# Two of eight tanh inputs made on GpSimd in SBUF, and TensorE's builds reordered, in an additive attention

**Trace summary.** One profiled execution on the slowest core, in us unless ns is written; L12 is line 12 of the kernel. 1 busy time (PEld: TensorE's weight loads), 2 busy tenths in 40 slices (PEclk: granted clock), 3 DMA queues, 4 the chain that ended last, 5 costly groups with the idle time before them and its releaser, 6 DMA issues.

```text
span 320.0 us, 6995 instructions
## 1 busy us (share of the span) xinstructions
PE 278.8 (87%) x2848; PEld 156.4 (49%) x2848; DVE 201.8 (63%) x626; ACT 150.7 (47%) x233; POOL 69.3 (22%) x82
## 2 busy tenths in 40 slices
PE   0488998889999889989988799899999999989990
PEld 0136655667866333334333234465555555554660
DVE  0048887956786766775878960445663656856676
ACT  1014111034634822324332258978888899685510
POOL 8717346113432700010010110000100010220055
PEclk9999999999999999999999959999999999999998
DMA  7999700000000000000100100100000000000001
GB/s 213 320 275 243 189 0 2 2 2 3 5 3 0 2 0 0 2 0 1 14 7 2 18 1 3 13 8 2 2 10 11 2 3 3 0 2 0 2 13 37
DMA packets 10435, 11.33 MB, mean 35 GB/s; under 512 B 8170, under 2 KB 8429, under 8 KB 10147
## 3 DMA queue, kind: packets, MB, share of 16 engines
q1 hardware_dynamic: 9168, 8.06, 10.5%
q10 hardware_dynamic: 803, 2.38, 2.2%
q0 software_dynamic: 432, 0.45, 0.9%
HBM read 10.65 MB, written 0.69 MB: 35 GB/s over the span
## 4 chain that ended last, share of the span: by engine, by line
PE 55%; DVE 22%; ACT 11%; issue 7%; DMA 3%; POOL 1%; ACTq 1%; POOLq 0%; DVEq 0%
PE ps L227 50%; ACT SP_ L504 6%; DMA xP<-in_patches_dram 3%; DVE mx L722 2%; DVE up_sb L899 2%; DVE up_sb L904 2%; PE ps L1481 1%; DVE mx L721 1%; DVE stat L580 1%; DVE mT L941 1%; ACT SP_ L438 1%; DVE yrec L748 1%; DVE mv L586 1%; ACT LQ_ L529 1%; DVE ast L938 1%
## 5 line engine op out<-in xcount | busy, mean ns | idle before, releaser
L504 ACT ACTIVATE SP_<-ps 128x1152 f32<-128x1152 f32 x64 | 68.7, 1129 | 14.5 <-PE ps L227 14.5
L301 POOL TENSOR_TENSOR rstd<-rstd,mhalf 96x4 f32<-96x4 f32 (+1 forms) x17 | 20.3, 1193 | 193.9 <-DVE rstd L591 193.7
L227 PE MATMUL ps<-TA,w 64*128 64x384 f32 (+1 forms) x240 | 54.7, 527 | 4.1 <-DVE up_sb L899 2.0
L453 ACT ACTIVATE up_sb<-ps 128x384 f32<-128x384 f32 (+1 forms) x44 | 21.5, 491 | 49.0 <-PE ps L227 48.3
L227 PE MATMUL ps<-RH,LQ_ 102*128 102x384 bf16 x192 | 40.2, 339 | 1.1 <-ACT SP_ L504 0.6
L227 PE MATMUL ps<-SP_,c 128*32 128x192 f32 x768 | 38.8, 336 | 1.5 <-DVE mT L941 0.6
L227 PEld LDWEIGHTS ps<-TA,w 64*128 64x128 f32 (+1 forms) x240 | 20.0, 182 | 22.3 <-issue 6.9
L227 PEld LDWEIGHTS ps<-SP_,c 128*32 128x32 f32 x768 | 22.9, 111 | 15.9 <-issue 11.9
L227 PEld LDWEIGHTS ps<-RH,LQ_ 102*128 102x128 bf16 x192 | 16.9, 101 | 18.5 <-ACT SP_ L504 9.3
L227 PE MATMUL ps<-up_sb,c 128*64 128x192 f32 (+1 forms) x176 | 24.0, 352 | 2.1 <-DVE up_sb L904 2.0
L904 DVE TENSOR_TENSOR up_sb<-up_sb,ps 128x384 f32<-128x384 f32 (+1 forms) x33 | 18.3, 554 | 10.9 <-PE ps L227 5.6
(11 more groups left out here) (241 smaller groups left out, 444.6 us busy)
## 6 DMA issues: line engine op xcount, KB each, us to landing
LQ_<-in_rep_dram SPq DMA_DIRECT2D x8, 576.0 KB, 20.0
w<-in_w_dram ACTq DMA_DIRECT2D x1, 1345.5 KB, 12.9
c<-in_c_dram SPq DMA_DIRECT2D x1, 1181.0 KB, 18.0
xP<-in_patches_dram SPq DMA_DIRECT2D x3, 256.0 KB, 4.1
xP<-in_patches_dram ACTq DMA_DIRECT2D x3, 256.0 KB, 7.9
out_dram<-Y SPq DMA_DIRECT2D x8, 48.0 KB, 1.7
sel<-in_sel_dram POOLq DMA_DIRECT2D x1, 352.0 KB, 7.4
qrows<-qp SPq DMA_DIRECT2D x8, 36.0 KB, 2.0
```

The lines of the kernel that those rows point to most:

```text
L227: return nc.tensor.matmul(out_, lhsT, rhs, start=start, stop=stop, **k)
L301: nc.gpsimd.tensor_tensor(part, part, mhalf[:, 0:tiles], ALU.pow).then_inc(S["rstd"], 1)
L453: nc.scalar.activation(silu[0:rows, m % 2, :], ps[0:rows, 3 * (m % 2), 0:CW], ACT.Silu).then_inc(S["silu"], 1)
L504: nc.scalar.activation(TH[:, r % 4, :, :], ps[:, 3 * (r % 2):3 * (r % 2) + 3, 0:CW], ACT.Tanh).then_inc(S["tanh"], 1)
```

**Starting point.**

| | before |
|---|---|
| time, median of 3 runs | 321.09 us (320.75 to 321.84) |
| profiled execution, its own time | 321.78 us |
| span of the profile | 320.0 us |
| TensorE (PE) busy | 278.8 us, 87% |
| VectorE (DVE) busy | 201.8 us, 63% |
| ScalarE (ACT) busy | 150.7 us, 47% |
| GpSimd (POOL) busy | 69.3 us, 22% |
| mean granted TensorE clock | 0.986 of full |

**Reference program.**

```python
def _L1_attn_ref(inputs, Wt, Wx, bh, Wa, ba):
    q = jnp.einsum('bld,du->blu', inputs, Wt)          # 8 x 192 x 32
    k = jnp.einsum('bld,ud->blu', inputs, Wx)
    beta = jnp.tanh(q[:, :, None, :] + k[:, None, :, :] + bh)   # 8 x 192 x 192 x 32
    alpha = jnp.einsum('bqku,u->bqk', beta, Wa[:, 0]) + ba[0]
    a = jax.nn.softmax(alpha, axis=-1)
    c_r = jnp.einsum('bqk,bkd->bqd', a, inputs)
    return c_r
```

**Modification.** Rounds 6 and 7 of each image from image 1 on are no longer built by TensorE. GpSimd adds f32 keys and f32 queries in SBUF, into two buffers that the first mixture has left free, and the tanh reads them there. For it the keys are made on 128 partitions (not 96), and TensorE multiplies the queries a second time in a layout of 4 queries x 32 units on the partitions, which VectorE copies to SBUF. The first two builds of an image are issued during the image before, and rounds 2 and 3 are built ahead of `values`. In the norm of the last stage, two transposes come before the last contraction. A maximum of the softmax goes to PSUM.

```diff
+POOL_ROUNDS = (6, 7)
+BUILT = [(b, r) for b in range(B) for r in range(RND) if b == 0 or r not in POOL_ROUNDS]
-                  ("wt", U), ("wx", 3 * U), ("wr", NE)):
+                  ("wt", U), ("wx", 4 * U), ("wr", NE)):
...
+            def tanh_inputs(b):
+
+                if b == 1:
+                    pool.wait_ge(S["ymT_mm"], PAIRS)
+                    pool.wait_ge(S["kp"], 2)
+                else:
+                    pool.wait_ge(S["pt2"], b - 1)
+                pool.wait_ge(S["kb"], b // 2 + 1)
+                pool.wait_ge(S["qs"], b // 2 + 1)
+                for k, r in enumerate(POOL_ROUNDS):
+                    if b > 1:
+                        pool.wait_ge(S["tanh"], (b - 1) * RND + r + 1)
+                    shape = [128, 3, 2, N]
+                    queries = qs[:, b * 2 * NCH:(b + 1) * 2 * NCH].rearrange("p (s j r) -> p j s r", s=2, j=3)[:, :, :, r]
+                    nc.gpsimd.tensor_tensor(pool_sums[k].rearrange("p j (s n) -> p j s n", s=2),
+                                            kb[:, b * N:(b + 1) * N].unsqueeze(1).unsqueeze(1).to_broadcast(shape),
+                                            queries.unsqueeze(3).to_broadcast(shape), ALU.add).then_inc(S["pool_sum"], 1)
+
+            for b in range(1, B):
+                tanh_inputs(b)
+                if b in (3, 6, 7):
+                    inv_root("z4", (3, 6, 7).index(b), rstd)
...
-                    act.wait_ge(S["bld_mm"], b * RND + (r + 1))
+                    if (b, r) in BUILT:
+                        n = BUILT.index((b, r))
+                        act.wait_ge(S["bld_mm"], n + 1)
+                        src = ps[:, 3 * (n % 2):3 * (n % 2) + 3, 0:CW]
+                    else:
+                        k = POOL_ROUNDS.index(r)
+                        act.wait_ge(S["pool_sum"], len(POOL_ROUNDS) * (b - 1) + k + 1)
+                        src = pool_sums[k]
                     after(act, "al_mm", b * RND // 2 + r // 2 - 1)
-                    nc.scalar.activation(TH[:, r % 4, :, :], ps[:, 3 * (r % 2):3 * (r % 2) + 3, 0:CW],
-                                         ACT.Tanh).then_inc(S["tanh"], 1)
+                    nc.scalar.activation(TH[:, r % 4, :, :], src, ACT.Tanh).then_inc(S["tanh"], 1)
...
+                    V_.tensor_copy(qs[:, c0 * CW // IB:(c0 + 1) * CW // IB], ps[:, 7, 4 * U:4 * U + CW // IB]).then_inc(S["qs"], 1)
...
-                    last = mm(bank(7, P, 4, U)[:, t, :], TB[:, a:a + P], w("wt"))
+                    mm(bank(7, P, 4, U)[:, t, :], TB[:, a:a + P], w("wt"))
+                for i in range(IB):
+                    last = mm(ps[U * i:U * i + U, 7, 4 * U:4 * U + CW // IB], w("wt"),
+                              TB[:, c0 * CW + i:(c0 + 1) * CW:IB], skip_group_check=True)
                 last.then_inc(S["q_mm"], 1)
...
-                after(pe, "tanh", b * RND + (r - 1))
+                n = BUILT.index((b, r))
+                if n > 1:
+                    pe.wait_ge(S["tanh"], BUILT[n - 2][0] * RND + BUILT[n - 2][1] + 1)
...
+            def opening(b):
+
                 if b % 2 == 0:
                     pe.wait_ge(S["kp"], b // 2 + 1)
-                if b % 2 == 0:
                     pe.wait_ge(S[f"ld_q{b // 2}"], 64)
-                for r in range(0, RND, 2):
-                    build(b, r)
-                    build(b, r + 1)
-                    if r:
-                        contract(b, r - 2)
-                    elif later:
-                        contract(b - 1, RND - 2)
...
+                build(b, 0)
+                build(b, 1)
+
+            def image(b):
+
+                if b:
+                    contract(b - 1, RND - 2)
+                build(b, 2)
+                build(b, 3)
+                if b > 1:
+                    values(b - 2)
+                if b:
+                    build(b, 4)
+                contract(b, 0)
...
+                build(b, 5)
+                contract(b, 2)
...
+                else:
+                    if b < B - 1:
+                        opening(b + 1)
+                    contract(b, 4)
...
+                    keys_first(b - 1)
+
+            opening(0)
             for b in range(B):
                 image(b)
...
-            contract(B - 1, RND - 2)
+            pe.wait_ge(S["tanh"], (B - 1) * RND + 6)
             last_transposes(0)
             last_transposes(1)
+            contract(B - 1, RND - 2)
```

More of the change, by code:

```diff
@@ L101, in early_fusion @@
             "dn_mm", "ym", "ymT_mm", "h2",
-            "z3", "aT_mm", "aT", "q_mm", "q_read", "k_mm", "qp", "kb", "kp", "bld_mm", "tanh", "al_mm", "amax", "aexp", "pn",
+            "z3", "aT_mm", "aT", "q_mm", "q_read", "k_mm", "qp", "qs", "kb", "kp", "pool_sum", "bld_mm", "tanh", "al_mm", "amax", "aexp", "pn",
             "pt2_mm", "pt2", "c_mm", "h3",
@@ L181, in early_fusion @@
         qr = sb("qr", [P, NT, U])
-        kb = xP[0:3 * U, 0:3, :].rearrange("p k n -> p (k n)")
+        flat = xP[:, :, :].rearrange("p k n -> p (k n)")
+        kb = flat[:, 0:TOK]
+        kr = flat[0:3 * U, TOK + TOK // 2:TOK + TOK // 2 + CW]
+        qs = flat[:, TOK + TOK // 2 + CW:TOK + TOK // 2 + CW + TOK // IB]
+        up_flat = up_sb[:, :, :, :].rearrange("p a b n -> p (a b n)")
+        pool_sums = [x.rearrange("p (j n) -> p j n", j=3) for x in (up_flat[:, 0:3 * CW], up_flat[:, 3 * CW:6 * CW])]
         khi = xP[0:3 * U, 3:5, :].rearrange("p k n -> p (k n)").bitcast(BF16)[:, 0:TOK]
@@ L336, in _ @@
                 inv_root("z3", g, rstd)
-            for g in range(PAIRS - 1):
-                inv_root("z4", g, rstd)
+            def tanh_inputs(b):
[18 more added lines that the diff above has]
+                    inv_root("z4", (3, 6, 7).index(b), rstd)
             def with_beta(t, n):
@@ L488, in biased_keys @@
                 act.wait_ge(S["k_mm"], c0 + 1)
-                nc.scalar.activation(kb[:, c0 * CW:(c0 + 1) * CW], bank(7, 3 * U, CW), ACT.Identity,
-                                     bias=c("bh")[0:3 * U]).then_inc(S["kb"], 1)
+                nc.scalar.activation(kb[:, c0 * CW:(c0 + 1) * CW], bank(7, 128, CW), ACT.Identity,
+                                     bias=c("bh")).then_inc(S["kb"], 1)
             for g in range(1, PAIRS):
@@ L870, in key_part @@
                     dve.wait_ge(S["kb"], c0 + 1)
-                    marked(V_.tensor_copy(khi[:, cols], kb[:, cols]))
+                    marked(V_.tensor_copy(khi[:, cols], kb[0:3 * U, cols]))
                 if part == 1:
@@ L875, in key_part @@
                 if part == 2:
-                    marked(V_.tensor_tensor(kb[:, cols], kb[:, cols], khi[:, cols], ALU.subtract))
+                    marked(V_.tensor_tensor(kr, kb[0:3 * U, cols], khi[:, cols], ALU.subtract))
                 if part == 3:
-                    marked(V_.tensor_copy(khi[:, cols], kb[:, cols]))
+                    marked(V_.tensor_copy(khi[:, cols], kr))
                 if part == 4:
@@ L882, in key_part @@
                 if part == 5:
-                    V_.tensor_tensor(RH[2 * U:3 * U, images, 0, :], pair(kb[2 * U:3 * U]), pair(khi[2 * U:3 * U]), ALU.subtract)
+                    V_.tensor_tensor(RH[2 * U:3 * U, images, 0, :], kr[2 * U:3 * U].rearrange("p (b n) -> p b n", b=2), pair(khi[2 * U:3 * U]), ALU.subtract)
                 if part == 6:
-                    V_.tensor_tensor(RH[2 * U:3 * U, images, 1, :], pair(kb[2 * U:3 * U]), pair(khi[2 * U:3 * U]), ALU.subtract
+                    V_.tensor_tensor(RH[2 * U:3 * U, images, 1, :], kr[2 * U:3 * U].rearrange("p (b n) -> p b n", b=2), pair(khi[2 * U:3 * U]), ALU.subtract
                                      ).then_inc(S["kp"], 1)
@@ L937, in shift_rows @@
                 dve.wait_ge(S["al_mm"], (b + 1) * RND // 2)
-                link(V_.tensor_reduce(ast[:, :, 0], bank(6, 128, 2, N), axis=X, op=ALU.max))
-                link(V_.tensor_scalar(ast[:, :, 1], ast[:, :, 0], c("ba"), None, ALU.add))
+                top = ps[:, 6, 2 * N:2 * N + 2]
+                link(V_.tensor_reduce(top, bank(6, 128, 2, N), axis=X, op=ALU.max))
+                link(V_.tensor_scalar(ast[:, :, 1], top, c("ba"), None, ALU.add))
                 for k in range(2):
@@ L1409, in attention_keys @@
                 pe.wait_ge(S["aT"], c0 + 1)
-                mm(bank(7, 3 * U, CW), w("wx"), TB[:, c0 * CW:(c0 + 1) * CW]).then_inc(S["k_mm"], 1)
+                mm(bank(7, 128, CW), w("wx"), TB[:, c0 * CW:(c0 + 1) * CW]).then_inc(S["k_mm"], 1)
             def attention_products(c0):
@@ L1453, in build @@
             def build(b, r):
-                after(pe, "tanh", b * RND + (r - 1))
+                n = BUILT.index((b, r))
+                if n > 1:
+                    pe.wait_ge(S["tanh"], BUILT[n - 2][0] * RND + BUILT[n - 2][1] + 1)
                 for j in range(3):
-                    last = mm(ps[:, 3 * (r % 2) + j, 0:CW],
+                    last = mm(ps[:, 3 * (n % 2) + j, 0:CW],
                               LQ[:, bass.ds(b, 1), RND * j + r, :].rearrange("p o q -> p (o q)"),
```

(49 more changed lines are left out.)

**Estimate beforehand.** TensorE was taken to pace the images, until relief of two builds brought it level with ScalarE. Minus 7.4 us (images), minus 0.3 us (transposes) and plus 1 us (added work) made about minus 6.7 us: 314.3 us, range 311.5 to 318.

**Effect.** New time over old: 0.9899, so faster.

The changed kernel took 318.54 us (median of 17 runs, 317.23 to 325.69) against 321.84 us of the kernel before on the same chips (17 runs). The ratio is 0.9899, 95% interval 0.9875 to 0.9923, so about 3.25 us are gained. Runs more than 1.5% slower than the fastest of the same kernel are left out of the ratio. 318.54 us lies outside the forecast range of 311.5 to 318, and the gain is a little under half of the forecast 6.8 us.

A forecast was written before the change was run, and what follows sets the result against it.

The forecast's parts named there:

- 1.0 to 1.1 us less in each of seven images: Additive attention, images 1 to 7: each shortens to about 9.5 us, in all minus 7.4 us.
- minus 0.3 us for the two transposes moved ahead: Last stage: the last transposes moved forward may give 0.3 us.
- plus 1 us for the added work: Extra query products and copies cost plus 1 us, half of them in the first mixture, where TensorE is busy.
- The mechanism: Images: TensorE sets the pace; leaving out two builds takes 1.07 us from it, to 8.9 us, level with ScalarE.
- The forecast length of 9.5 us: Each image: about 9.5 us, from 8.9 us of work on TensorE and ScalarE plus a few waits that stay.
- the factor of seven: Images: the saving of 1.0 to 1.1 us was counted in each of seven, giving minus 7.4 us.
- The tail: Last stage: the last transposes moved forward were to gain perhaps 0.3 us.
- bounded a sum by 3.0 us: GpSimd's sums: at most 3.0 us each, 6 us per image, within 9.5 us, so not pacing the stage.
- The other side that I named: Images: 5.8 us broadcast adds slow VectorE's softmax, 11.6 us per image, kernel about 327 us; slower by over 0.3%: 0.06.
- The proportion that I used as a bound: GpSimd's sum of 1152 values: at most in proportion to a 1.0 us add, 3 x 1.0 = 3.0 us.

**Why the prediction was right in its direction and wrong in its size.**

**What made the kernel faster.** The main cause is that two of eight builds per image left TensorE, in an order that has the next image's builds ready in time. Images 1 to 7 of the additive attention, each measured from its first tanh to that of the next, went from 74.93 to 70.26 us, 4.67 us less. With TensorE building every round again, and the added work and the new places of builds 2 to 4 left in, they took 74.86 us and the kernel 323.55 us against 321.66 us before (ratio 1.0041, 1.0005 to 1.0078). With the sums on GpSimd but TensorE's old order they took 72.10 us. So the sums alone gave 2.8 us and the new order 1.8 us more on top of them. The part of that order that could be run without the sums brought 0.7 us in five images, which the added work took back in the other two.

**The step that failed: 1.0 to 1.1 us less in each of seven images.** The forecast added up minus 7.4 us for the images, minus 0.3 us for the two transposes moved ahead and plus 1 us for the added work, in all minus 6.7 us. In the profiles the same three terms are minus 4.67 us, plus 0.12 us and plus 1.31 us, in all minus 3.24 us. The mechanism, TensorE setting the pace and being relieved of 1.07 us of builds, was right, and images 2, 3 and 6 did give 0.95, 1.03 and 1.02 us. The forecast length of 9.5 us was met by image 6 (9.43 us) but not by images 2 to 4 (9.79, 10.07 and 10.40 us), which were 10.74 to 11.10 us long before. What failed is the factor of seven:

- Image 5 gave 0.12 us. The first builds of image 6 are now issued an image earlier, and the key rows that they read are finished by VectorE only then: TensorE waited 1.09 us for the last of these key steps and ScalarE 0.80 us behind it. With VectorE's last four key steps moved ahead of the division of the softmax before them, image 5 took 9.59 us and not 10.32 us. I had looked at the order of TensorE alone and not at what its earlier builds would ask of VectorE. The trace of before could have told it: there the last key step ends at 250.98 us, 1.8 us before image 6's first tanh.
- Images 1 and 4 gave 0.70 and 0.68 us. They also hold the second query products of a coming pair: eight matmuls of 0.53 us stand in front of a build there. No run changed these products alone. But with every round built by TensorE and the products left in, images 1 and 4 took 0.27 and 0.32 us more than before and the other five 0.03 to 0.25 us less, which points to these products for the 0.3 us.
- Image 7 gave 0.17 us. It was at 9.67 us before, since its stretch ends with its last tanh. Images 5 and 6 each ended with 0.77 us in which ScalarE waited for TensorE ahead of the next image's first tanh; image 7 has no such wait behind it, so there was no 1.0 us to win.

**The cost of the added work was set too low.** I had put all of it at 1 us, half of it in the first mixture. The two groups of the mixture that hold it are 1.31 us longer in the profile (40.05 to 41.36 us), and the third group was 0.65 us longer as well in the run that keeps the added work and has GpSimd sum nothing. The 1.31 us are spent in the mixture alone, and what images 1 and 4 lose comes on top.

**The tail was wrong in sign.** I expected 0.3 us from the transposes moved ahead of the last contraction. With them moved back the stretch from the last tanh to the first gelu took 5.64 us against 5.88 us: TensorE takes its work in program order, so behind the transposes the contraction on which the last softmax hangs started 0.29 us after the last tanh and not 0.05 us. That is about 0.24 us lost.

**GpSimd was right.** I had bounded a sum by 3.0 us and said that it would not pace the stage. It took 2.12 us, two per image, and no tanh waited for one. The other side that I named (sums of 5.8 us, and VectorE's softmax slowed beside them) did not occur: the maximum over the scores took 0.57 us beside the sums and 0.56 us before.

**What the totals hold beside this.** The profile's last stage is 0.98 us longer than before. The granted clock was 0.64, 0.50, 0.50 and 0.65 of full in the four us from 284 us on, so at its lower level (1.2 GHz) for most of them. TensorE had been 27% and 39% busy in the two us from 281 us on, but in the kernel before it was 14% and 51% busy in the two us from 286 us on, at the same place of the work, and kept the full clock. Other profiles show the fall with the transposes in either place, so neither of the two explains it, and its cause stays open. On the other side the changed kernel's profile began 1.78 us ahead, in loading and the first matmuls. Without the two the profiles differ by 3.9 - 1.78 + 0.98 = 3.1 us, close to the 3.25 us of the timed ratio; that the timed runs hold both parts alike is not shown. Whether the changed kernel meets the lower clock more often stays open too: the median of the mean clocks was 0.977 in its runs and 0.981 in those of the kernel before that were timed beside the experiments. At one and the same mean clock, 0.981, three runs of the changed kernel have a median of 317.34 us and nine of those runs of the kernel before 321.64 us. The two sets were not timed together, so this is no more than a hint that the clock hides about 1 us of the gain.

**What to carry to other kernels.**

When work is taken off the engine that sets the pace, count the gain image by image and not by a factor: the last one has no successor to win from, those that carry other work pay for it, and one whose builds are issued earlier may now wait for a producer whose time was slack before. Before builds are moved ahead, list every input of theirs with the time at which it is ready in the trace of before. Moving a producer into an engine's idle time is not free if another engine works in SBUF at that time: here one VectorE cast, moved beside GpSimd's sums, took 1.89 us and not 0.35 us.

**What the runs showed of the hardware.**

**A VectorE cast stood still while GpSimd summed.** The cast of 96 x 384 f32 to bf16 in SBUF takes 0.35 us in the changed kernel. In the run that moved it into a stretch where GpSimd was adding in SBUF, it took 1.89 us: it started at 246.66 us and ended at 248.55 us, and GpSimd's two sums ended at 244.14 + 4.20 = 248.34 us. Not all of VectorE's work beside the sums was slowed: the maximum over PSUM took 0.57 us beside them, in this run and in the changed kernel, and 0.56 us in the kernel before, and a sum along 128 x 384 f32 in SBUF, with this one input, took 0.56 us (at 243.46 us in the changed kernel, under sums that end at 244.12 us) where it takes 0.54 to 0.56 us without them. GpSimd's sums were not slowed (4.20 us for two). The Trainium skill says in SBUF — State Buffer, section "SBUF: two separate sides", that VectorE and GpSimd share a pair of ports, for a VectorE operation in a two-port mode or with two inputs in SBUF, and that of the two engines the first to start holds the pair for its whole instruction while the other fully blocks; this trace agrees, with an end 0.2 us after GpSimd's, though no trace shows the mode in which the cast ran. In the changed kernel GpSimd's sums start behind VectorE's copies of the transposed softmax weights (idle before six of the seven pairs of sums 35.1 us, put down to these copies), and the four casts of this line there took 0.348 to 0.357 us.

**The larger, broadcast add was cheaper per value than the small, plain one.** GpSimd took 2.12 us for 1152 values per partition from two broadcast inputs, 1.8 ns for each, and 0.99 to 1.00 us for 384 from two plain inputs (an add of the first mixture), 2.6 ns for each. The proportion that I used as a bound was 40% too high; how much of the difference is a fixed cost was not measured.
